# V's bias as an add on VectorE, turned-tile copies on ScalarE

### What does this kernel compute?

```python
qkv = x @ w_qkv.T + b_qkv                 # x is layer-normed
qf, kf = features(q), features(k)         # normalise, @ omega, square * clipped exp
kv_cum = cumsum(kf (x) v) + carried state # chunk by chunk
out = (qf . kv_cum) / max(qf . k_cum, 1e-6)
x = x + layernorm(out @ w_out.T + b_out)
y = rails(layernorm(x))                   # einsum 'btri,hrij', then 'bthrj,hrkj'
x = x + layernorm(gelu(y) @ w_cproj.T)
```

### What does the change do?

V's bias leaves TensorE: the two-row matmul that added it goes, and the eviction of V moves from ScalarE (a copy) to VectorE (an add of a bias tile, loaded once and broadcast over the partitions). In exchange ScalarE makes the copies of the turned key features (`tk`) and contexts (`tc`), and of the second of the two turned x tiles of blocks 2 to 8 (it made both of blocks 9 to 15 already). The orders of both engines change with it.

```diff
             def proj_v(b, j, part):
...
                 for db in range(4 * part, 4 * part + 4):
-                    t.matmul(ps[:, :], xT[b % 2][:, tt * 1024 + db * 128:tt * 1024 + db * 128 + 128],
-                             wv_bf[:, db * 1024 + oh * 512:db * 1024 + oh * 512 + 512],
-                             start=(db == 0), stop=False)
+                    m = t.matmul(ps[:, :], xT[b % 2][:, tt * 1024 + db * 128:tt * 1024 + db * 128 + 128],
+                                 wv_bf[:, db * 1024 + oh * 512:db * 1024 + oh * 512 + 512],
+                                 start=(db == 0), stop=(db == 7))
                 if part:
-                    t.matmul(ps[:, :], ones2[:, :], biasrows[:, oh * 512:oh * 512 + 512],
-                             start=False, stop=True).then_inc(S["p_v"], 1)
+                    m.then_inc(S["p_v"], 1)
...
         def vector_program(v):
+            def evict_v(b, j):
+                oh, tt = j // 2, j % 2
+                v.wait_ge(S["p_v"], v_count(b, j))
+                if b == 0 and j == 0:
+                    v.wait_ge(S["dbv"], 16)
+                v.tensor_tensor(AP(va[b % 2], tt * 1056 + oh * 528, [[2 * 1056, 128], [66, 8], [1, 64]]),
+                                AP(psP[P_BANK["V", b, j]], 0, [[512, 128], [64, 8], [1, 64]]),
+                                AP(bvo, oh * 512, [[DM, 128], [64, 8], [1, 64]]),
+                                op=ALU.add).then_inc(S["v_v"], 1)
...
             for b in range(2, NC):
...
                 zn_k(b, 0)
                 zn_k(b, 1)
                 ln1_apply(b + 1, 0)
+                evict_v(b, 0)
                 ln1_apply(b + 1, 1)
                 if 2 <= b < 6:
                     rails_build(b - 2)
+                evict_v(b, 1)
                 norm_k(b, 1, (1,))
+                feat_k(b, 0)
                 tx(b + 1, 0)
-                feat_k(b, 0)
+                evict_v(b, 2)
                 zn_k(b, 2)
                 zn_k(b, 3)
-                tx(b + 1, 1)
+                evict_v(b, 3)
...
             for b in range(NC, NB):
...
                 if inner:
-                    tk(a, 0)
                     zn_q(a, 0)
                     zn_q(a, 1)
-                if z_in:
-                    tc(z, 1)
-                if inner:
-                    tk(a, 1)
...
                 norm_k(b, 0, (0, 1))
                 if inner:
+                    feat_q(a, 3)
+                evict_v(b, 0)
+                if inner:
                     mask(a, 0, 0)
-                    feat_q(a, 3)
                 zn_k(b, 0)
+                evict_v(b, 1)
                 zn_k(b, 1)
                 if inner:
                     mask(a, 0, 1)
+                evict_v(b, 2)
...
                 feat_k(b, 0)
                 zn_k(b, 2)
+                evict_v(b, 3)
                 zn_k(b, 3)
...
         def scalar_program(a_):
+            def tk(q, c):
+                a.wait_ge(S["p_tk"], 2 * (q - NC) + c + 1)
+                if q > NC:
+                    a.wait_ge(S["p_x"], 4 * (q - NC))
+                a.copy(kf[:, c * 1024:c * 1024 + 1024],
+                       psPt[P_BANK["TK", q, c]][:, :]).then_inc(S["a_tk"], 1)
+
+            def tc(q, c):
+                a.wait_ge(S["p_tc"], 2 * (q - NC) + c + 1)
+                if q > NC:
+                    a.wait_ge(S["p_o"], 4 * (q - 1 - NC) + 2 * c + 2)
+                a.copy(ctxT[c][:, :], psPt[P_BANK["TC", q, c]][:, :]).then_inc(S["a_tc"], 1)
...
-            def evict_v(b, j):
-                oh, tt = j // 2, j % 2
-                a.wait_ge(S["p_v"], v_count(b, j))
-                a.copy(AP(va[b % 2], tt * 1056 + oh * 528, [[2 * 1056, 128], [66, 8], [1, 64]]),
-                       AP(psP[P_BANK["V", b, j]], 0, [[512, 128], [64, 8], [1, 64]])
-                       ).then_inc(S["a_v"], 1)
...
             for b in range(2, NC):
...
                 square_k(b, 1)
-                evict_v(b, 0)
-                evict_v(b, 1)
                 feat_k(b, 0)
                 inv_k(b, 1, (1,))
-                evict_v(b, 2)
-                evict_v(b, 3)
+                tx(b + 1, 1)
                 feat_k(b, 1)
             for b in range(NC, NB):
...
                 evict_k(b, 0)
+                if inner:
+                    tk(q, 0)
                 evict_k(b, 1)
+                if z_in:
+                    tc(z, 1)
+                if inner:
+                    tk(q, 1)
                 square_k(b, 0)
                 if inner:
                     feat_q(q, 0)
...
                 evict_q(b, 2)
+                if inner:
+                    tc(q, 0)
                 if nxt:
                     tx(b + 1, 1)
...
         def sync_program(s):
...
             x_load(1, 0)
             x_load(1, 1)
+            s.dma_start(bvo[:, :], AP(bvo_row, 0, [[0, 128], [1, DM]])).then_inc(S["dbv"], 16)
```

More of the change, by code:

```diff
@@ L34 @@
 SEMS = (
-    "din", "deye", "dcst", "dcs2", "dwk0", "dwk1", "dwv0", "dwv1", "dwq", "dwo", "drt", "dbf", "dlo",
+    "din", "deye", "dcst", "dcs2", "dwk0", "dwk1", "dwv0", "dwv1", "dwq", "dwo", "drt", "dbf", "dbv", "dlo",
     "dxl0", "dxl1", "dao0", "dao1", "dai0", "dai1", "dxt0", "dxt1", "dx10", "dx11", "dl3",
@@ L39 @@
     "p_k", "a_zk", "a_sqk", "p_nk", "v_nk", "a_rnk", "p_mk", "v_znk", "a_fk", "v_fk",
-    "p_tk", "v_tk", "p_q", "a_zq", "a_sqq", "p_nq", "v_nq", "a_rnq", "p_bq", "v_znq", "p_mq",
-    "a_fq", "v_fq", "p_v", "a_v", "p_S", "a_S", "p_ks", "v_ks", "p_x", "v_A", "p_c", "v_ctx",
-    "p_tc", "v_tc", "p_o", "a_o", "v_sh", "v_s2", "a_r2", "v_x1", "v_s3", "a_r3", "v_lt",
+    "p_tk", "a_tk", "p_q", "a_zq", "a_sqq", "p_nq", "v_nq", "a_rnq", "p_bq", "v_znq", "p_mq",
+    "a_fq", "v_fq", "p_v", "v_v", "p_S", "a_S", "p_ks", "v_ks", "p_x", "v_A", "p_c", "v_ctx",
+    "p_tc", "a_tc", "p_o", "a_o", "v_sh", "v_s2", "a_r2", "v_x1", "v_s3", "a_r3", "v_lt",
     "p_tl", "a_tl", "p_rb", "v_rb", "p_ra", "a_ge", "p_cp", "v_oa", "v_sm", "a_rf", "v_nmf",
@@ L141, with tx_done @@
 F_BANK = {u: i % 2 for i, u in enumerate(F_USE)}
+def tx_done(b, tt):
+    if b < 2:
+        return "v_tx", 2 * b + tt + 1
+    if b <= NC:
+        return ("v_tx", b + 3) if tt == 0 else ("a_tx", b - 1)
+    return "a_tx", NC - 1 + 2 * (b - NC - 1) + tt + 1
 def v_count(b, j):
@@ L259, in build_nc @@
         lnx = [sba("lnx0", (128, DM), BF16), sba("lnx1", (128, DM), BF16)]
+        bvo = sba("bvo", (128, DM), F32)
         xT = [sba("xT0", (128, 2048), BF16), sba("xT1", (128, 2048), BF16)]
@@ L332, in tx @@
             def tx(b, tt):
-                freed = ("v_tx", 2 * b + tt + 1) if b <= NC else ("a_tx", 2 * (b - NC - 1) + tt + 1)
-                k = p_bank(("TX", b, tt), *freed)
+                k = p_bank(("TX", b, tt), *tx_done(b, tt))
                 t.wait_ge(S["v_lnx"], 2 * b + tt + 1)
@@ L338, in tk @@
             def tk(a, c):
-                k = p_bank(("TK", a, c), "v_tk", 2 * (a - NC) + c + 1)
+                k = p_bank(("TK", a, c), "a_tk", 2 * (a - NC) + c + 1)
                 t.wait_ge(S["v_fk"], 2 * a + 2)
@@ L343, in tc @@
             def tc(a, c):
-                k = p_bank(("TC", a, c), "v_tc", 2 * (a - NC) + c + 1)
+                k = p_bank(("TC", a, c), "a_tc", 2 * (a - NC) + c + 1)
                 t.wait_ge(S["v_ctx"], 6 * (a - NC) + 3 * c + 3)
@@ L365, in proj_k @@
                     if i == 0:
[L366 to L369, removed]
+                        for tt in range(2):
+                            done, count = tx_done(b, tt)
+                            t.wait_ge(S[done], count)
                     if b == 0 and i == 0:
@@ L389, in proj_v @@
                 if part == 0:
-                    p_bank(("V", b, j), "a_v", v_count(b, j))
+                    p_bank(("V", b, j), "v_v", v_count(b, j))
                     if b == 0 and tt == 0:
                         t.wait_ge(S["dwv%d" % oh], 16)
-                    if b == 0 and j == 0:
-                        t.wait_ge(S["a_hi"], 1)
-                        t.wait_ge(S["dlo"], 16)
                 ps = psP[P_BANK["V", b, j]]
                 for db in range(4 * part, 4 * part + 4):
-                    t.matmul(ps[:, :], xT[b % 2][:, tt * 1024 + db * 128:tt * 1024 + db * 128 + 128],
-                             wv_bf[:, db * 1024 + oh * 512:db * 1024 + oh * 512 + 512],
-                             start=(db == 0), stop=False)
+                    m = t.matmul(ps[:, :], xT[b % 2][:, tt * 1024 + db * 128:tt * 1024 + db * 128 + 128],
+                                 wv_bf[:, db * 1024 + oh * 512:db * 1024 + oh * 512 + 512],
+                                 start=(db == 0), stop=(db == 7))
                 if part:
-                    t.matmul(ps[:, :], ones2[:, :], biasrows[:, oh * 512:oh * 512 + 512],
-                             start=False, stop=True).then_inc(S["p_v"], 1)
+                    m.then_inc(S["p_v"], 1)
             def norm_k(b, h, halves):
@@ L466, in state @@
                 t.wait_ge(S["v_fk"], 2 * a + 2)
-                t.wait_ge(S["a_v"], v_count(a, 3))
```

(35 more changed lines are left out.)

### What did one profiled run look like?

The page is one execution under the profiler, slowest core; times in us unless marked ns, Lnnn a source line. Parts: engine busy times, 40 slices in busy tenths (PEclk is TensorE's granted clock), DMA queues, the critical chain, the costliest instruction groups (busy, mean ns, idle before and its releaser), DMA issues.

```text
span 1569.8 us, 26613 instructions; the slowest of 8 cores (1559.3 to 1569.8 us)
## 1 busy us (share of the span) xinstructions
PE 1462.8 (93%) x9724; PEld 747.6 (48%) x9864; DVE 742.9 (47%) x1164; ACT 708.3 (45%) x1104; POOL 53.6 (3%) x87
## 2 busy tenths in 40 slices
PE   4999989999999859999999999999999999999976
PEld 3566656566566524443444444444444444444432
DVE  4466546777777756633333333333333333333355
ACT  2677776677777634532222222222222222222397
POOL 2000000000000001100000000000000000000000
PEclk8999999999999979999999999999999999999998
DMA  9911101231222743505123123123113113113055
GB/s 183 174 56 56 55 28 68 96 102 64 80 102 70 139 177 121 194 20 96 16 39 54 16 39 54 16 39 54 21 34 54 23 32 54 24 30 54 0 177 198
DMA packets 46318, 114.23 MB, mean 73 GB/s; under 512 B 3921, under 2 KB 8145, under 8 KB 46161
## 3 DMA queue, kind: packets, MB, share of 16 engines
q0 software_dynamic: 31184, 69.51, 21.7%
q1 hardware_dynamic: 15010, 43.02, 8.3%
HBM read 129.59 MB, written 26.21 MB: 99 GB/s over the span
## 4 chain that ended last, share of the span: by engine, by line
PE 79%; ACT 6%; issue 4%; DVE 3%; DMA 2%; ACTq 2%; DVEq 1%; POOL 0%; POOLq 0%
PE psB L819 51%; PE psP L356 10%; PE psP L398 6%; PE psP L537 3%; PE psZ L793 2%; PE psPt L328 2%; DMA wk_bf<-wqkvT 1%; PE psP L402 1%; PE psF L424 1%; DMA wc<-wcT 1%; ACT lnt L1563 1%; DVE oacc L1235 1%; ACTq L1565 1%; PE psS L475 1%; PE psP L541 1%
## 5 line engine op out<-in xcount | busy, mean ns | idle before, releaser
L819 PE MATMUL psB<-wc,h 128*128 128x512 bf16 x4003 | 909.7, 382 | 24.3 <-DVE oacc L1235 14.4
L819 PEld LDWEIGHTS psB<-wc,h 128*128 128x128 bf16 x4096 | 392.2, 98 | 505.6 <-issue 61.8
L1250 DVE TENSOR_TENSOR oacc<-oacc,psB 128x1024 f32<-128x1024 f32 x224 | 273.5, 1221 | 538.8 <-PE psB L819 538.8
L1414 ACT ACTIVATE h<-psZ 128x1024 bf16<-128x1024 f32 x128 | 131.1, 1024 | 621.4 <-PE psZ L793 621.3
L356 PE MATMUL psP<-xT,wk_bf 128*128 128x256 bf16 x1024 | 131.0, 281 | 11.0 <-DMA wk_bf<-wqkvT 6.9
L398 PE MATMUL psP<-wv_bf,xT 128*128 128x512 bf16 x487 | 127.2, 386 | 4.1 <-ACT va L1361 1.6
L1415 ACT ACTIVATE h<-psZ 128x1024 bf16<-128x1024 f32 x128 | 130.2, 1017 | 0.0
L356 PEld LDWEIGHTS psP<-xT,wk_bf 128*128 128x128 bf16 x1024 | 99.8, 101 | 29.3 <-issue 15.5
L1284 ACT ACTIVATE zK<-psP,bqkv_sb 128x256 bf16<-128x256 f32 x128 | 53.4, 470 | 42.6 <-PE psP L356 42.3
L537 PE MATMUL psP<-wout_bf,ctxT 128*128 128x512 bf16 x234 | 61.8, 386 | 8.2 <-ACT zQ L1284 4.5
L356 PE MATMUL psP<-xT,wq_bf 128*128 128x256 bf16 x512 | 63.1, 272 | 4.4 <-DVE ctx L969 1.7
(11 more groups left out here) (139 smaller groups left out, 1124.0 us busy)
## 6 DMA issues: line engine op xcount, KB each, us to landing
wc<-wcT POOLq DMA_DIRECT2D x16, 2048.0 KB, 15.3
xl<-x_carry SPq DMA_DIRECT2D x16, 512.0 KB, 5.1
xl<-x_own SPq DMA_DIRECT2D x16, 512.0 KB, 4.1
ao_dr<-ao SPq DMA_DIRECT2D x32, 256.0 KB, 2.1
ai<-ao_dr POOLq DMA_DIRECT2D x16, 512.0 KB, 4.7
xt<-x_own POOLq DMA_DIRECT2D x16, 512.0 KB, 4.1
x_dr<-xt POOLq DMA_DIRECT2D x16, 512.0 KB, 3.0
y_out<-oacc SPq DMA_DIRECT2D x15, 512.0 KB, 2.9
```

The source lines that it names most:

```text
L819: m = t.matmul(psB[:, c:c + 512], hb[st % 3][:, cc * 512 + tt * 128:cc * 512 + tt * 128 + 128], wcb[grp % 2][:, cc * 1024 + oh * 512:cc * ...
L1250: v.tensor_tensor(acc, acc, part, op=ALU.add).then_inc(S["v_oa"], 1)
L1414: a.activation(hb[st % 3][:, b * 2048:b * 2048 + 1024], psZ[:, 0:1024], AF.Gelu)
```

### How fast was the old version?

| | |
|---|---|
| time, median of three runs | 1570.17 us |
| profiled execution: time, span of its slowest core | 1571.37 us, 1569.8 us |
| TensorE (PE) busy | 1462.8 us, 93% |
| VectorE (DVE) busy | 742.9 us, 47% |
| ScalarE (ACT) busy | 708.3 us, 45% |
| share of the chain that ended last: PE, ACT, DVE | 79%, 6%, 3% |

### Faster or slower?

The edit cost 1.2% of the run time.

The kernel became slower: 1590.01 us (median of four runs, 1587.52 to 1591.34) against 1571.06 us (the median before, by then of four runs), a ratio of 1.012 with a 95% interval of 1.0102 to 1.0139. All times here are medians of executions in which no die showed a lowered clock throughout.

The account below looks back on a forecast made before the run. TensorE was taken to bound the attention part. Removed matmuls (-10, -1), ScalarE copies in inner own blocks (+3), bias load (+1.5) and last-block copies (+1) gave -5.5 us, about 1564.5; predicted 1564 us, range 1553 to 1575.

Parts of the forecast that it names:

- the sum: Whole kernel: -10 + 3 - 1 + 1.5 + 1 = -5.5 us, giving about 1564.5 us.
- 11 from removed matmuls: Gain before the inner own blocks: 10 us from about 36 removed matmuls, and 1 us for the first own block.
- 1.5 for the load of the bias: Kernel start: the broadcast load of the bias shares it with the weights, +1.5 us.
- a loss of 4 us: Own blocks: +3 us over seven inner ones from ScalarE's copies, +1 us from the last block's slower copies.
- the first: Attention part: TensorE bounds it, VectorE and ScalarE below three quarters; removed TensorE work shortens time if no eviction becomes later.
- ScalarE's copies of key features and contexts: Inner own blocks: 2.0 us of copies ahead of query features, 0.5 us slack, so TensorE waits about 1.5 us each.
- The 1 us more for the last block's copies: Last block: its copies become slower, +1 us.
- The gain of the removed matmuls: Attention part: 64 two-row matmuls removed at an estimated 0.27 us each, 17 us; about 1.1 us per inner own block.
- those ahead of the inner own blocks: Before the own blocks: about 36 removed matmuls, 10 us, nearly all expected to arrive because VectorE has room there.
- the first own block's four: First own block: its removed matmuls, entered as a separate gain of 1 us.
- The strongest way to the other side: Inner own blocks: ScalarE's later queue also delays squares and key norms, losing 2.5 us each, about 1575 us; slower 0.22.

### Why was the prediction wrong?

The main cause of the outcome, by kernel time: V's adds, which the sum put at nothing in the own blocks, came to stand on VectorE in a part of an own block where it has less idle time than they take. The kernel went from 1571.1 to 1590.0 us, where about 1564.5 was forecast. With the copies of turned key features and contexts back on VectorE, the load of the bias later and V's last add earlier, it still took 1579.4 us; from there, giving V's eviction in the own blocks back to ScalarE, without the bias, made it 1563.7 us, and leaving the adds in place but making them an eighth as wide made it 1566.0 us. So it is the time of the adds on VectorE, not their order. In the inner block measured, VectorE's idle time from its masks to its statistics was 1.45 us before (0.21, 0.67 and 0.57 us ahead of single operations), and the change brought four adds with 0.60 us from one start to the next, 2.4 us. TensorE got the lost time as waits: after the change 2.7 us a block for a bank that V's eviction held; with that eviction moved ahead of the key features, as waits for context evictions, and the kernel stayed at 1587.8 us.

The 13 to 16 us that the adds made in these runs are not theirs alone. Where TensorE's granted clock stayed at 1.00, an inner block took 45.8 us before and 47.8 after the change (means of blocks 10 to 14). The edits split these 2.0 us: the copies on ScalarE cost 1.5 us, the adds 1.2 (1.5 by the run with the short ones), the late place of the last add 0.1 to 0.2, and the removed matmuls gave 0.8 back. So at an equal clock the copies cost as much as the adds or more; but they were in the forecast, and the adds were not. The rest of the 13 to 16 us came with falls of the clock, which were fewer without the adds (the table at the end). No run took the adds away and left the copies on ScalarE.

Half of the miss lies elsewhere (medians over the cores). Up to block 9 the sum had a gain of 9.5 us (11 from removed matmuls, less 1.5 for the load of the bias), and the kernel lost 3.0 there; from block 9 to the end of the attention part it had a loss of 4 us, and the kernel lost 14.6.

Point by point:

- The step that failed was the first: VectorE "below three quarters" busy was taken as room for the adds, and the sum had no term for VectorE in the own blocks. The runs showed 1.2 us of each inner block in its place. The share was a mean over parts that differ. In the block before, VectorE was busy for 9.8 of 14.3 us in the K part, while from its second mask to its statistics, 15 us later, it had no gap of 0.15 us or more. The change freed it of 2.0 us in the K part and added 1.9 us in the V part.
- ScalarE's copies of key features and contexts were expected to make TensorE wait 1.5 us in each inner block, for the bank of the query features. That was right: the K part went from 14.34 to 15.86 us, and with the copies back on VectorE it took 14.34 us again. The kernel then took 1583.8 us, 6 us of the 19, in a run in which 33 of 40 inner blocks had a lowered clock, against 16 of 40 after the change. The 1 us more for the last block's copies did not show: the stretch from block 15 to the first matmul with `w_cproj` became 0.6 us shorter.
- The start was expected to lose 1.5 us to the load of the bias, a term for which no row was given; block 1 began 3.9 us later. With the load issued only after K's weights it began at 36.2 us (36.6 before) and the kernel took 1585.4 us. In the trace the second half of K's weights came 2.6 us later, and TensorE's 24 K matmuls behind that wait took 5.3 us instead of 2.8, at a granted clock of 0.50.
- The gain of the removed matmuls was sized too low each, 0.27 us against 0.41 measured, and yet far too high in what arrives: 10 us were expected from those ahead of the inner own blocks. Blocks 2 to 8 gave 2.5 us. Block 1 lost 1.0 us: there V's matmuls waited 4.0 us for the first adds, which stood on VectorE behind x's statistics and norms, where a ScalarE copy had held them for 1.7 us. In blocks 2 to 7 TensorE waited 2.6 us in all for V's third quarter ahead of the next x tile. These waits are read from the traces; no run took them away, so where the rest of the 10 us went stays open. In an inner block four matmuls are 1.65 us, and 0.8 arrived even with V's eviction on ScalarE, the rest mostly turning into waits for context evictions. The sum also counted the first own block's four twice, about 1 us: among its 36 and by themselves.
- The strongest way to the other side was named as ScalarE's queue delaying the squares and norms, so that an inner block loses 2.5 us rather than 1.5 and the kernel takes 1575 us. That did not happen, as the K part lost 1.5. The time did end beyond 1575, but by VectorE and by the gain that did not arrive.

The Trainium skill, in "VectorE: DVE Perf Modes", § "The TRN2 errata", gives a float32 tensor_tensor add as (N+151)/0.96, 691 ns for 512 columns; the trace agrees, with 682 ns for V's add, which reads one operand from PSUM and writes bf16. ScalarE's copy that the add replaced took 579 ns, so the exchange was not dear in itself. It was dear where it stood.

### What carries over to other kernels?

Before work moves from one engine to another, cut a period of the kernel into its parts and read the receiving engine's idle time in the very part in which the work will stand; a busy share over whole blocks can be even and still hide a part without gaps. If an eviction comes late, moving it earlier in a full queue may only choose which later eviction TensorE waits for, as it did here. A quick proof is to keep the order and make the suspect operations short: if the time falls, it was their length. And before causes are ranked by kernel times, compare blocks that ran at the same granted clock: here the clock made a large part of the differences.

### What did the runs show of the hardware?

A wait of TensorE can cost more than its length, because the granted clock may fall behind it. With the copies back on VectorE, the context matmuls of block 11 waited 2.89 us for V, and then came this stretch on core 1:

```profile
344.47:349.00 4.53, 4.53 (x55) 3.62 (x52) 4.08 (x11) 3.84 (x7) 0.00 (x0) 0.62 0.14 51
```

```profile
344.14 0.22 PE L524 MATMUL psP<-S_sb,qf 128*128 128x130 bf16 x1 [2.89 <-DVE va L896]
...
344.50 3.07 PE L366 MATMUL psP<-xT,wq_bf 128*128 128x256 bf16 x16
...
355.03 1.91 PE L366 MATMUL psP<-xT,wq_bf 128*128 128x256 bf16 x16
```

The clock of this stretch is a mix of the 2.4 and the 1.2 GHz level, and sixteen Q matmuls took 3.07 us where the next sixteen in a row took 1.91 us. It does not always fall: after the change the same matmuls of the same block and core waited 2.70 us, and the block kept a clock of 1.00. What decides is not shown. The traces of all eight cores give, for blocks 10 to 14 (the block's time is the mean over the blocks of the median of those cores on which it ran at 1.00):

| kernel | block at clock 1.00, us | blocks below 1.00, of 40 (5 on each core) |
|---|---|---|
| before | 45.83 | 0 |
| after the change | 47.84 | 16 |
| V's fourth eviction earlier | 47.70 | 0 |
| copies back on VectorE (blocks 11 to 14) | 46.35 | 33 |
| bias load later | 47.84 | 14 |
| all three edits | 46.18 | 16 |
| the same, adds made short | 44.68 | 0 |
| the same, V on ScalarE | 45.00 | 3 |

The blocks below 1.00 had a clock of 0.96 or 0.97 and took 0.8 to 1.6 us more. With all three edits, block 10 took 46.0 to 46.1 us on the four cores where the clock kept up, and 47.6 to 47.7 us on the others. So part of what these edits should have given went into the clock: blocks 10 to 14 took 4.6 us more than before (233.7 against 229.1), and at a clock of 1.00 it would have been some 1.8 us, an estimate from the table.

The Trainium skill says of this, in "TensorE: Matmul & The Clock Gate", § "HAM oscillation", that waits for data can bring the array back to half rate again and again; the trace agrees in its kind, with the 3.07 against 1.91 us above, here behind waits for evictions.
